# A mid-group wait for landed rows in the dispatch scatters of a mixture-of-experts block

**Trace summary.** How to read it: one execution, slowest core, us unless ns; L and a number is a source line. 1 busy time by engine, 2 the same in 40 slices (tenths; PEclk the granted TensorE clock), 3 DMA queues, 4 the chain that set the end, 5 groups by cost and what they waited for, 6 DMA issues and landing times.

```text
span 402.1 us, 5284 instructions
## 1 busy us (share of the span) xinstructions
PE 260.3 (65%) x1503; PEld 185.6 (46%) x1503; DVE 250.1 (62%) x691; ACT 152.4 (38%) x275; POOL 228.8 (57%) x235
## 2 busy tenths in 40 slices
PE   8686847766665658350008699999659676666081
PEld 6564746755555557350003455555335443433060
DVE  4879696777869695734000548898448544557481
ACT  2363524244443433040003557776436544333000
POOL 0102777657777777677674432377775777774100
PEclk9686665566666665565556989999879979888686
DMA  7997020203000000000007304324141411000398
GB/s 202 416 408 282 27 78 28 80 16 106 24 14 12 14 13 15 14 16 12 13 14 137 80 22 85 76 62 96 47 90 39 92 42 28 26 19 15 102 375 361
DMA packets 39096, 36.16 MB, mean 90 GB/s; under 512 B 29035, under 2 KB 31660, under 8 KB 39074
## 3 DMA queue, kind: packets, MB, share of 16 engines
q1 hardware_dynamic: 29474, 25.71, 21.1%
q0 software_dynamic: 7264, 5.87, 5.3%
q10 hardware_dynamic: 2336, 4.33, 2.8%
HBM read 16.23 MB, written 21.36 MB: 94 GB/s over the span
## 4 chain that ended last, share of the span: by engine, by line
DVE 26%; PE 21%; POOL 17%; issue 15%; DMA 9%; ACT 8%; POOLq 1%; SPq 1%; DVEq 0%; ACTq 0%
POOL token_out L523 10%; POOL slot_rows L487 7%; PE psD L1136 5%; DMA token_out<-ys,meta 4%; PE psD L1208 4%; DMA x_flat<-token_out 3%; DVE mix L889 2%; DVE mix L884 2%; DVE squares L766 2%; ACT hid L654 2%; DVE rows L863 2%; DVE x L895 2%; PE psX L1195 2%; PE psM L1090 2%; PE psT L1128 2%
## 5 line engine op out<-in xcount | busy, mean ns | idle before, releaser
L487 POOL DMA_INDIRECT slot_rows<-rows,slots x128 | 127.2, 994 | 66.9 <-issue 39.6
L523 POOL DMA_INDIRECT token_out<-ys,meta x94 | 94.6, 1006 | 61.6 <-issue 32.7
L1208 PE MATMUL psD<-hid,w_in 128*64 128x256 f32 x320 | 47.6, 421 | 28.1 <-DVE with_b L977 25.4
L977 DVE TENSOR_TENSOR with_b<-psD,b_all 128x256 f32<-128x256 f32 x40 | 16.9, 423 | 52.0 <-POOLq L510 37.2
L1208 PEld LDWEIGHTS psD<-hid,w_in 128*64 128x64 f32 x320 | 21.8, 145 | 43.9 <-issue 26.9
L664 ACT COPY yT<-psD 128x256 f32<-128x256 f32 x40 | 15.0, 375 | 69.4 <-PE psD L1208 69.4
L766 DVE TENSOR_REDUCE squares<-sq 128x16 f32<-128x1024 f32 x16 | 19.5, 1216 | 27.0 <-ACT sq L607 26.3
L1136 PE MATMUL psD<-kc,x1T 128*128 128x128 f32 x128 | 27.6, 403 | 6.5 <-ACT x1T L600 6.5
L1136 PEld LDWEIGHTS psD<-kc,x1T 128*128 128x128 f32 x128 | 25.8, 308 | 9.5 <-ACT x1T L600 5.9
L1195 PE MATMUL psX<-xT,w_in 64*128 64x256 f32 x160 | 26.4, 455 | 0.0
L654 ACT ACTIVATE hid<-psX,b_in 128x512 f32<-128x512 f32 x40 | 25.4, 692 | 2.0 <-PE psX L1195 2.0
(11 more groups left out here) (175 smaller groups left out, 525.0 us busy)
## 6 DMA issues: line engine op xcount, KB each, us to landing
slot_rows<-empty_row SPq DMA_DIRECT2D x8, 660.0 KB, 8.1
slot_in<-slot_rows SPq DMA_DIRECT2D x7, 660.0 KB, 4.8
x_in<-in_x_dram SPq DMA_DIRECT2D x8, 512.0 KB, 4.1
token_out<-zero_row SPq DMA_DIRECT2D x8, 512.0 KB, 11.0
slot_rows<-rows,slots POOLq DMA_INDIRECT x128, 2.2
w_in<-in_L_ffn_w_dram SPq DMA_DIRECT2D x24, 64.0 KB, 2.2
token_out<-ys,meta POOLq DMA_INDIRECT x94, 2.2
x_in<-token_out SPq DMA_DIRECT2D x2, 512.0 KB, 4.0
```

Of the source, the lines that this page charges most:

```text
L487: pool.indirect_dma_start(out=slot_rows, out_offset=bass.IndirectOffsetOnAxis(ap=slots[G.u][:, s:s + 1], axis=0), in_=rows[G.u][:, s, :], ...
L523: pool.indirect_dma_start(out=token_out, out_offset=bass.IndirectOffsetOnAxis(ap=ids[:, UT * b + i, 1:2], axis=0), in_=ys[b][:, i, :], in_ ...
L977: nc.vector.tensor_tensor(with_b2[:], psD[:, 512 * w + 2 * P:512 * w + 2 * P + UT * C].rearrange("p (i c) -> p i c", c=C), b2_all[:, bass. ...
L1208: last = nc.tensor.matmul(psD[a * C:(a + 1) * C, 512 * w:512 * w + 2 * P], w2_in[u][:, half, :], hid[w][:, half, a, :], start=(half == 0), ...
```

**Starting point.**

| | before |
|---|---|
| median of 3 runs | 403.36 us (399.6 to 404.74) |
| profiled execution | 403.85 us, span 402.1 us |
| PE busy | 260.3 us (65%) |
| DVE busy | 250.1 us (62%) |
| ACT busy | 152.4 us (38%) |
| POOL busy | 228.8 us (57%) |
| dispatch scatters (L487) | 128, 127.2 us busy, 994 ns mean |
| first and last dispatch scatter start at | 37.6 and 210.1 us |

**Computes.**

```python
x = x + conv_ref(layernorm_c(x), W, b)        # channel gate + spatial gate
t = to_tokens(x)                              # 16384 tokens of 64 values
h = layernorm_t(t)
probs = softmax(h @ gate_w + gate_b)          # 8 experts, top 1
idx = argmax(probs); prb = probs[idx]
pos = running count of each expert's tokens   # capacity C = 2560
buf[idx, pos] = h                             # dispatch, dropped if pos >= C
y = relu(buf @ w1 + b1) @ w2 + b2             # per expert, 64 -> 256 -> 64
t = t + y[idx, pos] * prb                     # combine
```

**Change tried.** Inside the loop over the sixteen scatters of a group, before the ninth, GpSimd waits until the first eight scatters of this group have landed (each adds 16 to `rows_out` of its buffer), and then raises the semaphore `dispatching` once more, as it does at the start of a group.

```diff
                 start(dispatching)
                 for s in range(S):
+                    if s == S // 2:
+
+                        pool.wait_ge(rows_out[G.u], G.half * S * 16 + S // 2 * 16)
+                        start(dispatching)
                     pool.indirect_dma_start(
                         out=slot_rows, out_offset=bass.IndirectOffsetOnAxis(ap=slots[G.u][:, s:s + 1], axis=0),
                         in_=rows[G.u][:, s, :], in_offset=None,
```

**Estimate beforehand.** GpSimd's dispatch scatters were taken to set the front stage's end; six waits of 1.75 us, 10.5 us, less 2.07 us of slack leave about 8.4 us that go through to the end: 411.6 us predicted, range 407.5 to 415 us.

**Outcome.** Run time went up by 2.0%.

| | before | with the change |
|---|---|---|
| median of 10 runs each | 403.86 us (399.6 to 405.31) | 411.66 us (409.95 to 414.1) |
| ratio, 95% interval | | 1.0201 [1.0165, 1.0237] |
| profiled execution | 403.85 us, span 402.1 us | 410.92 us, span 409.2 us |
| first dispatch scatter starts at | 37.62 us | 39.01 us |
| last dispatch scatter starts at | 210.07 us | 220.22 us |

The change makes the kernel 2.0% slower. The interval reaches to both sides of 2%, but it is clear of no difference.

The account below looks back on a forecast made before the run.

Parts of the forecast that it names:

- GpSimd sets the end of the front stage: Front stage: from the last slots on, GpSimd's last scatter at 210.07 us and its landing lead straight into the slot load.
- The price of one wait, 1.75 us: Before each group's ninth scatter: landing 2.14 plus restart 0.9 us, 3.0 us instead of 1.28 us, 1.75 us more per group.
- The way out that the forecast named: Next scatter prepared during the wait, so restart costs nothing: 0.86 us a group, 3.1 us in all, time 406.5 us.
- The waits of the first two groups are free: Groups 0 and 1 pay nothing, since GpSimd idles 4.35 us before group 2.
- VectorE doesn't bind: VectorE's wait for the rows of two groups before keeps some 10 us of slack and shouldn't bind.
- The sum in the front stage, 8.4 us: Groups 2 to 7 pay 6 x 1.75 = 10.5 us; 2.07 us of slack take a part, about 8.4 us left.
- the 8.4 us "go through to the end": After the front stage: the about 8.4 us left from the waits reach the kernel's end.

**Why the prediction was right, and the one step that missed.**

The prediction said 411.6 us, 407.5 to 415 us; the median was 411.66 us. (Its own sum, 8.4 us on 403.36 us, gives 411.8 us.) The main cause of the slowdown is that GpSimd, which alone sets the end of the dispatch stage, now stands still in each of the eight groups until its eighth scatter has landed. These eight gaps cost 14.0 us beyond the usual spacing, of which 8.1 us are left at the end of the stage. With the same instructions, but a wait for the group's slots, which is always met, the kernel took 403.86 us against 403.74 us before.

- **GpSimd sets the end of the front stage.** Forecast from a chain that goes from the last scatter through its landing into the first slot load, by which SyncE opens the expert stage. It held: the last scatter starts at 220.22 us instead of 210.07 us, and the slot load 2.21 us later in both kernels.
- **The price of one wait, 1.75 us.** Forecast as a landing of 2.14 us and a restart of 0.9 us in place of a spacing of 1.28 us. The trace of the change shows 2.15 us and 0.8 us, and the eight gaps average 1.75 us beyond the usual 0.30 us. The way out that the forecast named, a restart that costs nothing, didn't come about. With three waits in a group, behind four scatters each, the gap was 2.04 us, as behind eight: what is waited for is one landing, not the bytes in flight. The Trainium skill, "DMA: Bandwidth & Descriptors", section "Anatomy of one DMA — SWDGE (gpsimd) path", fits the time in us of a DMA on GpSimd's path as 2.0 plus bytes over 436e3; an estimate by it for 128 rows of 264 bytes is 2.08 us. The measured 2.15 us agrees.
- **The waits of the first two groups are free.** Forecast from 4.35 us of idle time before group 2. With the wait in groups 0 and 1 alone the kernel took 404.75 us against 404.54 us, and group 2 started 46.3 us after the first scatter, against 46.1 us.
- **VectorE doesn't bind.** Forecast with some 10 us of slack for VectorE's wait, before it fills `rows`, on the scatters of two groups before. It held: in the change VectorE doesn't once wait for scatters. But the slack shrinks from group to group: for the last group it fills `rows` at 183.93 us, 7.4 us after the scatters that it needs have landed, where the kernel before had 13.9 us. With three waits a group VectorE waited for scatters four times, 19.3 us in all, so that slack does end.
- **The sum in the front stage, 8.4 us.** From the first to the last scatter the change took 181.2 us, the kernel before 172.5 us: 8.8 us more. The gaps' 14.0 us less the idle time used up (5.9 of the 6.1 us by which the idle time ahead of the groups went beyond the usual spacing) are 8.1 us; the scatters themselves, 127.8 us busy against 127.2 us, are the other 0.6 us.
- **The step that missed: the 8.4 us "go through to the end".** The profiled spans differ by 7.1 us. That is 1.4 us of a later first scatter (39.01 against 37.62 us), plus 8.8 us of the front stage, minus 3.1 us from the first slot load on (186.8 against 189.8 us). The first term isn't the doing of the waits, since no scatter has been sent yet; over the eight profiles of the two kernels and their variants the first scatter starts at 37.2 to 39.0 us, and why isn't shown. The last term goes with TensorE's clock: it rose to 2.4 GHz sooner, 3.1 us after the slot load against 4.9 us, and a spell at 1.2 GHz of some 3.4 us, which began 18.6 us after the slot load in the kernel before, wasn't there. Counted from the slot load, the changed kernel was 0.9 us ahead at the first scatter of the experts' results, and 2.45 us at the ninth, behind that spell. A second profile of each kernel gave 1.4 + 8.3 - 1.3 us. So two terms of opposite sign that the forecast didn't hold offset each other in part, and that the total came out so close is luck to that extent. The same shows with the wait in the last two groups alone: from the first scatter of these groups to the last it took 3.3 us more, but the kernel only 1.4 us.

How much of the shorter stretch behind the slot load is chance stays open: two executions of the kernel before differ by 1.5 us in it (189.8 and 188.3 us), and the kernel whose wait is always met had 187.7 us. Both profiles of the change, 186.8 and 187.0 us, are the shortest of all eight, though.

**What to carry to other kernels.**

A wait for an engine's own transfer cost the landing of the last one plus the restart, less one spacing, each time, here 1.75 us against scatters that otherwise follow at 1.28 us, and no less behind four scatters than behind eight. Where the engine that waits sets the end of a stage, count the waits, then take off the idle time that the engine has before each later hand-over: here two waits ahead of an idle stretch of 4.35 us were free, and two behind the last one took 3.3 us of the stage. And look past the stage: here the time from the slot load to the end was 186.8 to 189.8 us, less where the clock came up sooner, and that range is wider than the price of a single wait.

**What the runs showed of the hardware that wasn't expected.**

At the end of the front stage TensorE has no matmul for 28.5 to 37.0 us (58.0 us with three waits in a group). Then it runs eight matmuls on a constant tile, which the kernel sends as soon as the last scatter is issued; they start at 1.2 GHz, some 1.1 us before the slot load. In four profiles the clock rose to 2.4 GHz between 3.7 and 4.9 us after the slot load (granted clock of the first 8 us 0.67 to 0.77), and it fell back to 1.2 GHz for about 3.4 us some 17 to 22 us after the slot load; the rest of the kernel took 188.3 to 189.8 us. In the other four it rose between 1.6 and 3.3 us after the slot load (0.79 to 0.89) and didn't fall there; the rest took 186.8 to 187.7 us. The kernel before in both its profiles, the one with three waits in a group and the one with the wait in groups 0 and 1 were on the first side; both profiles of the change, the one with the wait in the last two groups and the one with the wait that is always met were on the second.

Just ahead of the fall in the kernel before TensorE had stood still for 1.46 us, waiting for a copy by ScalarE. But in the changed kernel it stood still as long at the same place (the second line below), and the clock stayed up. So that pause alone doesn't make the clock fall, and what decides between the two sides isn't shown.

```profile
230.35 0.44 PE L1179 MATMUL psM<-kc,x_flat 128*128 128x128 f32 x2 [1.46 <-ACT x_flat L639]
...
239.63 0.44 PE L1183 MATMUL psM<-kc,x_flat 128*128 128x128 f32 x2 [1.46 <-ACT x_flat L643]
```

Some waits cost more than the landing and the restart: in the two profiles of the changed kernel the wait of group 2 left a gap of 2.38 and 2.37 us where most others left about 2.0 us, and with three waits a group two gaps were 4.16 and 3.26 us. What they wait for the trace doesn't tell.
